# Another order of the parts of five interleaved streams, in an opening, a repeated body and a closing

### Which function is being tuned?

```python
h = maximum(layernorm(x), 0); x = x + L0(h, adj, ...)   # 12-head attention with an edge mask
h = maximum(layernorm(x), 0); x = x + L1(h, adj, ...)   # 2 x: directed attention over projections, layer norm, relu
h = maximum(layernorm(x), 0); x = x + L2(h, adj, ...)   # 2 x: softmax(h h^T) * adj, upper, diagonal and lower values
h = maximum(layernorm(x), 0); x = x + L3(h, adj, ...)   # 12-head attention with adj as bias, output projection
```

### What was edited?

The five strings of the opening, the body (SyncE's excepted) and the closing are replaced by others of the same length with the same number of each digit and of `w`. The instructions, their operands and what each part waits for by step are the same; the round of the PSUM banks follows the new order of TensorE. The strings of the opening, and the first string lines of the body and the closing:

```diff
 OPENING = {
     "tensor":
-        "320140000011132231213242443403011000002200411113001000223112020222111313133010210000222220200000"
-        "1111113000110110110000002",
+        "301420000011221321133242443430011000002200114113100002310122022022111331133100100200222220200100"
+        "0131111000110110101002000",
     "vector":
-        "0w3202414013w2043ww1w14320000ww001w1110002112231124w0103203230ww22120w10330w10w01233w020w12w1124"
+        "w003340w4202w3141w12w1230w000w004w11110002121232114w0103203230w1w220w100w01332w01233w02120w11w24"
     "scalar":
-        "12043ww0w0432423110w00ww011100023200213031114244111w02232w00w22123033000w110230330w1021412w03100"
+        "0w3w0042www314034120012w011000212003123031112444111w02232w010w2223030030w112030330w10211214w1000"
     "pool":
-        "402024313104011320w002ww1w0132100202ww11010012202002101110031110",
+        "003432240110431210w002w1ww0131200202w1w1010102202001032111001110",
     "sync":
-        "w30241wwww0ww123www4ww000111w0222www133302ww1302www01w01",
+        "w0w341ww2www0123w40wwww00111w0222www133302w13w02ww0w1w01",
 }
 BODY = {
     "tensor":
-        "232031121221010303304343121231321122240441443343142232332121414410404232342432233301002004404203"
+        "203231121221100330304343112231312122204414443314342323232211414104404332242432233310002004420403"
     "vector":
-        "322002044032111234424121113320343434212422132233423002324142042433113100143222340030232224431404"
+        "320202204410312132442131134120343431242224132233230023424421042431313100314232240032342023214404"
     "scalar":
-        "034100124134420321003143313113442311121240334404224103414021123024003143211420442422400342223230"
+        "043101024143422130030134113313112344121204330442244134100413120224003112431244024242423042023231"
     "pool":
-        "003232201143323232214114343312204434343320220404423310040404431331010034421101010042442121140032"
+        "003230221341323232214114343324024343433120220404430310404044313310120041421010100424421211032302"
     "sync":
         "20103444243121400030423201114103431222021404233313",
 }
 CLOSING = {
     "tensor":
-        "203231112220010133303414322231123212104444143343142223332121141440404223342342233130000204440204"
+        "203231121221010033304343112232321221104441443314342232332121141440204423324342233130002004420404"
...
     "scalar":
...
-        "213321322033223222333223322223231333333333323",
+        "213321322332322232323233222223333333331332033",
     "pool":
...
-        "21131032322113332322233323233313323",
+        "21131332221133323222333123333203323",
```

More of the change, by code:

```diff
@@ L114 @@
     "tensor":
-        "320140000011132231213242443403011000002200411113001000223112020222111313133010210000222220200000"
-        "1111113000110110110000002",
+        "301420000011221321133242443430011000002200114113100002310122022022111331133100100200222220200100"
+        "0131111000110110101002000",
     "vector":
-        "0w3202414013w2043ww1w14320000ww001w1110002112231124w0103203230ww22120w10330w10w01233w020w12w1124"
-        "w0w001w01033322213w32120ww0020441211033113w00w0010210w102202w21w10000202012101010101011w30001211"
-        "0000112101011011",
+        "w003340w4202w3141w12w1230w000w004w11110002121232114w0103203230w1w220w100w01332w01233w02120w11w24"
+        "31ww0001w203023123w214230w01020w11023311w3000041w10021202w012w210w000210202101100101201213w00011"
+        "1001010101011011",
     "scalar":
-        "12043ww0w0432423110w00ww011100023200213031114244111w02232w00w22123033000w110230330w1021412w03100"
-        "w01011w22220330122210121031331w31w01240w022w022w21120040110101w00301221000010000011203",
+        "0w3w0042www314034120012w011000212003123031112444111w02232w010w2223030030w112030330w10211214w1000"
+        "3w201102w02212033221103123011w1301w302022w0w12122w2040104w1010221000311000010000011032",
     "pool":
-        "402024313104011320w002ww1w0132100202ww11010012202002101110031110",
+        "003432240110431210w002w1ww0131200202w1w1010102202001032111001110",
     "sync":
-        "w30241wwww0ww123www4ww000111w0222www133302ww1302www01w01",
+        "w0w341ww2www0123w40wwww00111w0222www133302w13w02ww0w1w01",
 }
@@ L130 @@
     "tensor":
-        "232031121221010303304343121231321122240441443343142232332121414410404232342432233301002004404203"
-        "343443232020021010343403043344412113110010314404004343131132121404014104400023224221121420010110"
-        "404242243232010120210011134330332",
+        "203231121221100330304343112231312122204414443314342323232211414104404332242432233310002004420403"
+        "433443322200210010443303043344421113110031014044004433113132121440014104400032224221142120101010"
+        "044242243232110020210011143330332",
     "vector":
-        "322002044032111234424121113320343434212422132233423002324142042433113100143222340030232224431404"
-        "040323033243344034113430203103044224211204333401141343330042010101434144304400140224041314214100"
-        "330322310444012202404441103121212040200410011201330102420320211441433421000123313010002214232323"
-        "101311021122312441213031431",
+        "320202204410312132442131134120343431242224132233230023424421042431313100314232240032342023214404"
+        "040332330243344341134030032103042424421102334301114334034200310104143441304400402240411143214103"
+        "030320241340412020441214043121210240002410011013301202240320241411431320410023310100123024232321"
+        "301113201122124412313310431",
     "scalar":
-        "034100124134420321003143313113442311121240334404224103414021123024003143211420442422400342223230"
-        "144001033021402013223413011420432203100303301140333434120011214413201312433402412203104331421141"
-        "44122014440402311223200243124230440130233142104420322020023312000101342233431130423",
+        "043101024143422130030134113313112344121204330442244134100413120224003112431244024242423042023231"
+        "044010303022401013242313011432224003100303013403313434210011244131013221433404212204303113412414"
+        "14412201440403212123002243234121440030233142140420320022021302030101422333411330432",
     "pool":
-        "003232201143323232214114343312204434343320220404423310040404431331010034421101010042442121140032"
-        "212121103",
+        "003230221341323232214114343324024343433120220404430310404044313310120041421010100424421211032302"
+        "121211043",
     "sync":
@@ L151 @@
     "tensor":
-        "203231112220010133303414322231123212104444143343142223332121141440404223342342233130000204440204"
-        "433343322200020143104430302334441113113010104440030334413121201140014410440023222241122100011100"
-        "22223032111202000111033333222332211121133333223321121122113333332222233323332222333333333323",
+        "203231121221010033304343112232321221104441443314342232332121141440204423324342233130002004420404"
+        "433343322200200143104403304233441113111301004404003343431211421100014410440023222241122101001100"
@@ L155 @@
+        "22232302011202101011303333223232211121133333122313221212133333312222233333322222333332333333",
     "vector":
[L156 to L159, removed]
@@ L160 @@
-        "3323",
+        "320040222041312123442411112333043432242124232331302043242412042431313100123422034303202421342400"
+        "403420332433443411034100323034034422421142303304114343130020341010414341230244020140113404141343"
+        "232000132042104040444312041122421010020410011012331220302020113314233120001101020312023321231013"
+        "120221213210331131321223122311212123313132322123332323212232332333132322232332323333332323333333"
+        "3233",
     "scalar":
-        "043002411314204030231313413121432341121140434304002244114311222304001312143242042442240032422313"
@@ L163 @@
-        "440001013304022041322331011342224000331334000310132343411100213143421023312202444130330414211414"
-        "041221440144023112232320032213303042011120220320020321320001021233333112332113122331313131233111"
-        "213321322033223222333223322223231333333333323",
+        "040302111434421000231331413323141231410214344304224103401411232020403211143240422424023024423213"
+        "044001100331402202423331011422423003031334000113304233241110022114431313032420414203330414211444"
+        "121021440144023112232320023123331002010241203202020021320310032123333113232113123231313131323111"
@@ L166 @@
+        "213321322332322232323233222223333333331332033",
     "pool":
-        "003230221134233232421114343321204434433032242004423310040404341331010044120110100224213110023212"
-        "21131032322113332322233323233313323",
+        "003232214312333220214114343322044344333012220404433104004043413311002044210110100223124110302212"
+        "21131332221133323222333123333203323",
     "sync":
-        "20103444243121400030423201114130432122021023331321323233",
+        "20103444243121400030423201114130432122021032331321323233",
```

### Where does the old version spend its time?

The page is one execution under the profiler, slowest core; times in us unless marked ns, Lnnn a source line. Parts: engine busy times, 40 slices in busy tenths (PEclk is TensorE's granted clock), DMA queues, the critical chain, the costliest instruction groups (busy, mean ns, idle before and its releaser), DMA issues. The chain is left out here.

```text
span 2827.8 us, 85379 instructions
## 1 busy us (share of the span) xinstructions
PE 2684.8 (95%) x32384; PEld 2018.8 (71%) x32384; DVE 2458.8 (87%) x6758; ACT 1940.5 (69%) x6754; POOL 1410.7 (50%) x2331
## 2 busy tenths in 40 slices
PE   5789999999999999999999999999999999999996
PEld 4567777777777777777777777777777777777764
DVE  7878888889888888889889889888899889888885
ACT  7557676676677776676676776776776676766653
POOL 1745554554544554554554544554555544544553
PEclk9999999999999999999999999999999999999998
DMA  7322332233232332332233332333233233332320
GB/s 204 103 50 54 58 66 56 57 65 60 52 65 55 58 65 56 56 66 58 55 65 61 55 61 60 59 60 58 57 63 65 49 62 62 57 58 54 56 40 23
DMA packets 546322, 175.69 MB, mean 62 GB/s; under 512 B 513664, under 2 KB 545664, under 8 KB 545664
## 3 DMA queue, kind: packets, MB, share of 16 engines
q1 hardware_dynamic: 536704, 157.64, 30.2%
q10 hardware_dynamic: 9216, 12.59, 1.3%
HBM read 31.72 MB, written 12.58 MB: 16 GB/s over the span
## 5 line engine op out<-in xcount | busy, mean ns | idle before, releaser
L991 PE MATMUL bank<-w_hi,ht 128*128 128x384 f16 x3840 | 1041.9, 327 | 0.3 <-DVE t L920 0.3
L991 PE MATMUL bank<-ht,w_hi 128*128 128x128 f16 x9216 | 823.7, 220 | 41.7 <-DMA ht<-qk 34.0
L991 PEld LDWEIGHTS bank<-ht,w_hi 128*128 128x128 f16 x9216 | 722.7, 98 | 117.0 <-issue 66.9
L991 PE MATMUL bank<-ht,w_lo 128*128 128x128 f16 x4608 | 800.1, 220 | 0.0
L991 PE MATMUL bank<-w_lo,ht 128*128 128x384 f16 x1920 | 627.5, 327 | 0.0
L729 ACT ACTIVATE t<-t,few 128x128 f32<-128x128 f32 x1536 | 595.9, 398 | 7.7 <-POOL qk L602 1.9
L991 PEld LDWEIGHTS bank<-w_hi,ht 128*128 128x128 f16 x3840 | 379.4, 99 | 229.8 <-issue 3.5
L991 PEld LDWEIGHTS bank<-ht,w_lo 128*128 128x128 f16 x4608 | 453.7, 98 | 0.0
L588 POOL TENSOR_TENSOR h<-h,row 128x384 f32<-128x384 f32 x256 | 258.2, 1009 | 173.7 <-DVE h L970 173.6
L593 POOL TENSOR_TENSOR few<-few,powers 128x1 f32<-128x1 f32 x256 | 141.5, 553 | 380.8 <-DVE few L828 380.5
L720 ACT ACTIVATE qk<-bank 128x256 f16<-128x256 f32 x576 | 210.1, 377 | 167.5 <-PE bank L991 167.4
(11 more groups left out here) (123 smaller groups left out, 5398.8 us busy)
## 6 DMA issues: line engine op xcount, KB each, us to landing
x<-in_x_dram SPq DMA_DIRECT2D x64, 192.0 KB, 2.3
out_dram<-h ACTq DMA_DIRECT2D x64, 192.0 KB, 1.9
ht<-qk SPq DMA_TRANSPOSE x384, 2.8
w_hi<-in_weights_dram SPq DMA_DIRECT2D x9, 576.0 KB, 5.0
w_lo<-in_weights_dram SPq DMA_DIRECT2D x8, 576.0 KB, 5.3
adj<-in_adj_dram SPq DMA_DIRECT2D x64, 64.0 KB, 2.2
row<-in_rows_dram SPq DMA_DIRECT2D x1, 1920.0 KB, 9.7
row<-in_rows_dram SPq DMA_DIRECT2D x1, 1536.0 KB, 10.9
```

Source lines behind the costliest of these rows:

```text
L991: m = nc.tensor.matmul(out, a, b, start=(first and n == 0), stop=(last and n == 3 * len(left) - 1))
```

### How long did it take before?

| what | us |
|---|---|
| time, three runs | 2839.28, 2841.44, 2843.20 |
| span of the profiled execution (first to last instruction) | 2827.8 |
| TensorE matmul busy | 2684.8 (95%) |
| VectorE busy | 2458.8 (87%) |
| ScalarE busy | 1940.5 (69%) |
| GpSimd busy | 1410.7 (50%) |

### Did it help?

Change in run time: +3.2%.

| | kernel before | kernel after |
|---|---|---|
| time, median (lowest to highest) | 2840.36 us (2836.85 to 2843.20) | 2931.22 us (2929.30 to 2934.66) |
| span of the profiled execution | 2827.8 us | 2929.6 us |

The new order is slower: ratio 1.0321, 95% interval 1.0306 to 1.0335. The predicted 2830 us, and the range up to 2856 us, are missed on the other side.

A forecast was written before the change was run, and what follows sets the result against it. The prediction took TensorE to bound the kernel, with no work removed or added. From 2841.4 us it subtracted 8 us for the middle and 3 us for the opening, 0 for the end: 2830 us, range 2806 to 2856 us.

The forecast's parts named there:

- TensorE bounds the middle: Repeated middle: TensorE is busy 490.66 of 500 us, VectorE 445.08, so no order can take more than the 2% idle.
- balanced alike: Body strings: swaps of near neighbours, some on every engine, together, were taken as a schedule as balanced as the old.
- a sixth of the waits: Middle, 280 to 2700 us: about a sixth of TensorE's 46.8 us of waits for turns, masks and probabilities won, 8 us.
- The strongest way to the other side: Body: an unready part goes first, VectorE cannot catch up; waits grow by a third, 16 us, time 2854 us; slower 0.24.
- The opening brings the first product forward by 3 us: Opening: norm and turn of stream 0 back to back give 1.15 us, earlier loading perhaps 2 us: 3 us.
- The end moves by nothing: Last stretch, 25.48 of 40 us busy: one or two streams left, their chain is latency, order moves little: 0 us.

### Why was the prediction wrong?

The main cause of the measured outcome is that VectorE's instructions last longer, because GpSimd's 1.0 us additions of the value bias now run at the moments when VectorE reads two tensors from SBUF, and such an instruction is then held until the addition ends. By what exceeded the usual length of each instruction, VectorE was lengthened by 126 us in the new order against 35 us in the old; 86 us and 5 us of that fell under these additions. With each of these additions, from every stream's second graph on, replaced by a fill of the same length that reads nothing, the new order took 2858.4 us instead of 2931.2, and the old one 2834.1 us, unchanged. That removes 73% of the loss: 24.3 us are left of 90.9 us.

Point by point:

- *TensorE bounds the middle, so no order can win more than the 2% it idles.* Nothing measured speaks against it: the waits were 50.4 us in the 2420 us from 280 to 2700 us. It bounds the gain only, and says nothing of a loss.
- *The strings differ by swaps of near neighbours on every engine together, so they are balanced alike, and win a sixth of the waits, 8 us.* This step failed. The middle lost 81.7 us over 55 graphs; the new body alone, between the old opening and closing, took 2911.2 us. The part that the argument was made for came true, the wait for the turn's DMA, which transposes a layer's activations, fell from 29.2 to 13.1 us. But the sum has no term for instructions that change their length: it takes every length of the old order as given, and puts at nothing the lengthening that made most of the loss. VectorE's sum of the two masked halves of a directed layer's scores (L934) took 0.29 us in the old order, where an addition of GpSimd that it met was nearly always within its last 0.05 us, and 0.63 us (median) in the new one, where 57 of 128 met one with 0.4 us or more left. TensorE's wait for the normalised masks, which come behind it on VectorE (L944, L950), rose from 12.3 to 52.4 us, and fell to 8.4 us with the fills.
- *The strongest way to the other side: a part that is not ready put ahead of a ready one, with VectorE too full to catch up, 16 us.* The direction was right, and the mechanism named is at most the smaller part; the larger part is lengthened instructions, which it did not name. The waits of the middle rose from 50.4 to 113.1 us; with the fills they were 63.8 us and the middle lost 13.3 us. The largest waits left then are for the loaded edges and the transposed probabilities, 18.3 and 24.5 us (0.8 and 5.3 us before). That they come from parts brought forward on TensorE, and that they make up the 13.3 us, is argued, not shown: VectorE is then also still lengthened by 44 us, against 31 us with the fills in the old order.
- *The opening brings the first product forward by 3 us.* The first half was right, the second failed: norm and turn of the first stream run back to back, and its transposing DMA is issued 2.5 us earlier (16.07 us, was 18.60). But it lands 6.3 us after its issue instead of 2.9 us, so the first product starts 0.9 us later (22.42 us, was 21.51). The trace shows the DMA busier in the first 20 us (a share of 0.88 and 292 GB/s, against 0.74 and 243); and two weights issued ahead of it were still on their way, which landed at 20.18 and 21.78 us, just ahead of it; that they held it back was not tried. By the end of the first graph 13.7 us were lost between the two traces, 10.4 us with the fills in both. Most of this arises behind the first product: from 60 to 100 us TensorE was busy 21.8 us instead of 27.8, and its mean granted clock was 0.60 instead of 0.85, a mix of its levels of 1.2 and 2.4 GHz; which of its waits there is the origin was not tried.
- *The end moves by nothing.* It missed by a little: what follows the 55 graphs of the middle took 6.3 us longer, and 0.9 us longer with the fills.

The Trainium skill (SBUF — State Buffer, section Who interferes with whom) says that a VectorE instruction with two SBUF inputs contends with a GpSimd instruction that reads SBUF, but not with one that only writes it, and that the one that loses is fully blocked while the other has the shared port for its whole instruction. The traces agree for these additions and fills: VectorE's L934 was held in 57 of 57 overlaps with the additions and in 0 of 55 with the fills, it ended 148 ns behind the addition, and its instructions with one operand in PSUM were held in none. They differ for GpSimd's one-column powers (0.55 us), which read SBUF too: VectorE's normalising product (L950), with two SBUF operands, started during one of them (L593) 57 times in the new order and was lengthened in none.

What stays open is which engine's changed string moved the additions onto these instructions. It is not TensorE's by itself: with TensorE's new body alone the lengthening was 25 us, with it put back 137 us. Nor is it the place of ScalarE's value copies alone: with nine of them put back in the body the lengthening was 137 us and the kernel took 2957.3 us. VectorE's and GpSimd's own strings were not tried by themselves. The traces show that GpSimd's string bunches the additions: 47 of the 192 now follow directly on another addition of a value bias, where 7 did; that this is the origin is not shown.

### What carries over to other kernels?

Before reordering in-order streams, list which VectorE instructions read two tensors from SBUF and which long GpSimd instructions read SBUF: their lengths are no constants but depend on each other's moments. A schedule in which minimum and mean of such a group agree (0.29 and 0.30 us for L934 in the old order) has avoided the meetings, if only by 0.05 us as here. Such a hold shows as a longer instruction and not as a wait, so compare the mean per group, and the engine's busy total at equal instruction counts, ahead of the waits. Strings that were fitted together are exchanged together: exchanging TensorE's body string alone cost 66 us in the old order and 80 us in the new.

### What did the runs show of the hardware that was not expected?

- The hold goes both ways. Nine additions of GpSimd that started in the same moment as VectorE's residual addition (L909, which kept its 0.56 us) took 1.42 to 1.43 us, where one by itself takes 1.01. On average an addition took 1006 ns in the old order and 1074 ns in the new.
- GpSimd's selection of a triangle (L564), with a single SBUF input, holds VectorE as well: VectorE's masked sum (L944) was lengthened in 28 of 29 overlaps with it in the new order.
- A fill by GpSimd of 1088 fp32 columns (994 to 1017 ns over 177 of them) neither holds VectorE nor is held.
